# Gathers issued group by group, each group after the rows of the one before

## The chip, the cores and the metric

The kernel runs on one core of a Trainium2 chip. A core has TensorE (PE, matrix products; PEld in the profile is its weight load), VectorE (DVE), ScalarE (ACT), GpSimd (POOL), SyncE (SP) and 16 DMA engines. The metric is device time in microseconds (us) for one launch.

## The reference

A recommendation model's tower: 26 embedding tables are looked up for 2048 samples, all pairs of the 27 feature vectors of a sample are multiplied, and a three-layer perceptron takes the result.

```python
e = jnp.stack([tbl_0[ids[:, 0]], ..., tbl_25[ids[:, 25]]], axis=1)      # 2048 x 26 x 128
combined = jnp.concatenate([dense_output[:, None, :], embeddings], axis=1)
interactions = jnp.einsum('bfd,bgd->bfg', combined, combined)
iu, ju = jnp.triu_indices(F, k=1)
interactions_flat = interactions[:, iu, ju]
z = jnp.concatenate([dense_output, interactions_flat], axis=1)
h = jnp.concatenate([z, r_dense_output], axis=1)
h = jnp.maximum(h @ W_top1 + b_top1, 0.0)
h = jnp.maximum(h @ W_top2 + b_top2, 0.0)
y = h @ W_top3
```

## The kernel before

The batch of 2048 samples is worked in 8 duos of 256 samples, each of two tiles of 128. Ten small tables ("hot", 1000 or 1250 rows) stay in SBUF; their lookup is a product of a one-hot matrix, which DVE builds (L730), with the table on PE (L431). The other 16 tables (NG = 16) stay in HBM; their rows are fetched by POOL with an indirect DMA: one instruction (L354) fetches 128 rows of 512 bytes, those of one table for one tile, which is 64 KB. Four such gathers form a group n. There are TILES * NG / 4 = 64 groups (`T_GROUPS`), four for each tile and eight for each duo.

A group goes to slot n % 5 of the buffer `E` (`SLOTS` = 5). Its four gathers each add 16 to the semaphore `gathered_in[n % SLOTS]`, so a full group adds 64. PE waits for that (L412), turns the four blocks with four transposes into a PSUM bank (L415, the step "T" of group n), and ACT copies the bank into `ET` (L633, L642), where the pair products ("gram", L457) read it. A fill of a PSUM bank also frees the slot: POOL, ahead of group n, waits until group n - 5 has been turned (L352). Beyond that wait and the two on the index loads (L347, L350) POOL issues its gathers one after the other, and has nothing else to do after its first instructions (L339 to L343).

Every engine runs its own instructions in order. The order of the steps is written out once (`STEPS`, `steps_of`): in half h (one tile) PE does the grams of the tile before, then the half's turns spread among hot products and perceptron parts (L500 to L518). PE, ACT and DVE walk the same list. After the last turn stand the grams of the last tile, the turning of its pair products (L468 to L485) and the perceptron of the last duo.

At the start SP loads the first indices (L376), then the tables for ACT and DVE to split into two parts (L369, L601, L736, L741); DMAs of SP run on queue q1, those of ACT (identifier loads, L322, and dense rows) on q10, and the gathers of POOL on q0.

Of the kernel before, what the change touches and what calls it, by code (L numbers as in the profile page):

```python
# [14 lines left out]
def dlrm_program(nc, dense_pairs, dense_rows, gather_idx, hot_idx, gathered, small, W1_dense, W1_pairs,  # L15
# [20 lines left out]
    SLOTS = 5  # L36
# [155 lines left out]
    def feature_and_tile(n, i):  # L192

        return (4 * n + i) % NG, (4 * n + i) // NG
# [8 lines left out]
    with ctx:  # L203
# [9 lines left out]
        def sems(name, n):  # L213
            return [sem(f"{name}{i}") for i in range(n)]
# [65 lines left out]
        gathered_in = sems("gathered_in", SLOTS)  # L280
# [19 lines left out]
        def wait_full(eng, fill):  # L300
            bank, _, filled = PLACE[fill]
            eng.wait_ge(bank_full[bank], filled)
            return psB[bank], bank_out[bank]
# [32 lines left out]
        @block.gpsimd  # L336
        def _(pool):
            for k in K_KINDS:
                nc.gpsimd.iota(row_int[:, ROW_BASE[k]:ROW_BASE[k] + k], pattern=[[1, k]], base=0,  # L339
                               channel_multiplier=k).then_inc(row_int_ready, 1)  # L340
            nc.gpsimd.memset(ident[:, :], 0.0).then_inc(zeroed, 1)
            pool.wait_ge(zeroed, 1)
            nc.gpsimd.affine_select(out=ident[:, :], in_=ident[:, :], compare_op=ALU.not_equal,  # L343
                                    fill=1.0, base=0, pattern=[[-1, P]],
                                    channel_multiplier=1).then_inc(ident_ready, 1)
            pool.wait_ge(ident_ready, 1)
            pool.wait_ge(gidx_in[0], 16)  # L347
            for n in range(T_GROUPS):
                if n == FIRST // 4:
                    pool.wait_ge(gidx_in[1], 16)  # L350
                if n >= SLOTS:
                    wait_full(pool, ("T", n - SLOTS))  # L352
                for i in range(4):
                    nc.gpsimd.indirect_dma_start(  # L354
                        E[:, n % SLOTS, i, :], None, gathered[feature_and_tile(n, i)[0]],
                        bass.IndirectOffsetOnAxis(ap=gidx[:, 4 * n + i:4 * n + i + 1], axis=0),
                    ).then_inc(gathered_in[n % SLOTS], 16)
# [547 lines left out]
```

## Time and profile before

| | us |
|---|---|
| median of 3 runs | 392.62 (392.41 to 394.51) |
| profiled execution | 392.04 |
| its span, first to last instruction | 390.2 |
| busy: PE, DVE, POOL, ACT | 359.3, 271.5, 244.2, 146.4 |

The profile is of one execution. Busy time is the time in which an engine had an instruction recorded; idle time is shown with what ended it, its releaser. "issue" is time in which the engine waited for nothing that the profile shows. A DMA shows twice: as the instruction that issues it, on an engine, and as packets on a queue later. A packet is counted in the window in which it starts.

### The profile page before, as it was taken

How to read it: one execution, taken by the hardware profiler on the slowest of the kernel's cores; microseconds unless marked ns; L12 is line 12 of the kernel's file. 1: busy time of each engine (PE TensorE's matmuls, PEld its weight loads, DVE VectorE, ACT ScalarE, POOL GpSimd, SP SyncE). 2: the span in 40 equal slices, each digit the busy share in tenths (PEclk: the TensorE clock that was granted, in tenths of full speed). 3: DMA queues.
4: the chain of work that ended last, by engine and by line, in shares of the span. 5: the costliest groups of instructions: out<-in, count | busy, mean ns of one | idle time of the engine just before them, and what ended most of it. 6: DMA issues, size and time to landing. Idle time of an engine off the chain costs nothing.

```text
span 390.2 us, 10182 instructions
## 1 busy us (share of the span) xinstructions
PE 359.3 (92%) x4392; PEld 338.8 (87%) x4392; DVE 271.5 (70%) x365; ACT 146.4 (38%) x355; POOL 244.2 (63%) x264
## 2 busy tenths in 40 slices
PE   0877789978999999999999999999999999999997
PEld 0766689968998899998998899998998999999976
DVE  2999978896757877586757967486775957663141
ACT  3766333742333423353324432343323413334341
POOL 5777727777767757675776757575675757673000
PEclk9999999999999999999999999999999999999999
DMA  6999643422424323232224213232223313211000
GB/s 182 257 254 245 218 130 101 122 75 57 106 72 114 84 61 83 82 97 69 79 79 123 83 50 101 84 94 77 70 83 93 94 47 103 61 50 34 13 3 0
DMA packets 19776, 37.38 MB, mean 96 GB/s; under 512 B 5931, under 2 KB 8627, under 8 KB 19733
## 3 DMA queue, kind: packets, MB, share of 16 engines
q0 software_dynamic: 8192, 16.79, 16.1%
q1 hardware_dynamic: 5492, 9.85, 9.4%
q10 hardware_dynamic: 6048, 10.10, 8.4%
q8 instruction: 35, 0.57, 0.6%
q14 instruction: 9, 0.07, 0.1%
HBM read 36.71 MB, written 0.01 MB: 94 GB/s over the span
## 4 chain that ended last, share of the span: by engine, by line
PE 62%; DVE 30%; DMA 3%; issue 2%; ACT 2%; SPq 1%; DVEq 0%
PE psB L431 26%; DVE one_hot L730 21%; PE psB L506 9%; PE psG L457 8%; PE psB L513 7%; PE psB L415 5%; PE psB L500 3%; DMA ET<-tbl 3%; DVE ZH L560 2%; DVE tab_lo L741 2%; PE psB L518 2%; DVE Zp L785 1%; DVE S L777 1%; DVE tab_lo L736 1%; PE psB L468 1%
## 5 line engine op out<-in xcount | busy, mean ns | idle before, releaser
L354 POOL DMA_INDIRECT E<-tbl,gidx x256 | 243.3, 950 | 110.5 <-issue 74.1
L730 DVE TENSOR_TENSOR one_hot<-oidx,psR 125x1024 fp32r<-125x1024 int32 (+1 forms) x176 | 199.9, 1168 | 57.0 <-PE psB L431 52.8
L431 PE MATMUL psB<-one_hot,tab_hi 125*128 125x256 f32 x672 | 120.1, 299 | 12.7 <-ACT tab_hi L601 9.2
L431 PE MATMUL psB<-one_hot,tab_lo 125*128 125x256 f32 x672 | 111.2, 286 | 4.3 <-DVE tab_lo L741 2.9
L431 PEld LDWEIGHTS psB<-one_hot,tab_hi 125*128 125x128 f32 x672 | 94.3, 193 | 18.3 <-issue 12.5
L431 PEld LDWEIGHTS psB<-one_hot,tab_lo 125*128 125x128 f32 x672 | 93.6, 192 | 6.1 <-DVE tab_lo L741 4.2
L457 PE MATMUL psG<-ET 128*52 128x52 f32 x2048 | 56.2, 213 | 8.8 <-DVE S L777 6.7
L633 ACT COPY ET<-psB 128x512 f32<-128x512 f32 x64 | 41.7, 652 | 58.2 <-PE psB L415 58.2
L457 PEld LDWEIGHTS psG<-ET 128*52 128x52 f32 x2048 | 52.1, 128 | 12.9 <-DVE S L777 9.6
L653 ACT COPY ET<-psB 128x256 f32<-128x256 f32 x80 | 27.5, 404 | 41.4 <-PE psB L431 41.4
L662 ACT COPY S<-psG 116x208 f32<-116x208 f32 x64 | 21.3, 333 | 55.0 <-PE psG L457 52.4
L777 DVE COPY_PREDICATED S<-second,psG 116x208 f32<-116x208 int32 x64 | 24.2, 388 | 25.0 <-ACT S L662 25.0
L415 PE MATMUL psB<-ident,E 128*128 128x128 f32 x256 | 38.5, 272 | 0.9 <-DVE w1d_lo L764 0.9
L506 PE MATMUL psB<-Zp,w1p_hi 128*128 128x256 f32 x192 | 35.8, 282 | 0.0
L513 PE MATMUL psB<-ZH,w 128*128 128x256 f32 x128 | 30.7, 384 | 0.0
L415 PEld LDWEIGHTS psB<-ident,E 128*128 128x128 f32 x256 | 29.6, 140 | 1.2 <-issue 1.1
L506 PEld LDWEIGHTS psB<-Zp,w1p_hi 128*128 128x128 f32 x192 | 29.6, 189 | 0.1
L506 PE MATMUL psB<-Zp,w1p_lo 128*128 128x256 f32 x96 | 27.1, 282 | 0.0
L513 PEld LDWEIGHTS psB<-ZH,w 128*128 128x128 f32 x128 | 23.1, 190 | 2.9
L592 ACT ACTIVATE ZH<-psB,b1s 128x256 f32<-128x256 f32 x16 | 7.6, 476 | 28.7 <-PE psB L506 28.7
L506 PEld LDWEIGHTS psB<-Zp,w1p_lo 128*128 128x128 f32 x96 | 18.2, 190 | 0.0
L594 DVE TENSOR_SCALAR ZH<-psB,b1s 128x256 f32<-128x256 f32 x16 | 7.7, 482 | 11.9 <-PE psB L506 11.9
(55 smaller groups left out, 207.0 us busy)
## 6 DMA issues: line engine op xcount, KB each, us to landing
oidx<-hot_idx ACTq DMA_DIRECT2D x35, 256.0 KB
E<-tbl,gidx POOLq DMA_INDIRECT x256
ET<-tbl SPq DMA_DIRECT2D x3, 448.0 KB
oidx<-hot_idx SPq DMA_DIRECT2D x5, 256.0 KB
dense<-dense_pairs SPq DMA_DIRECT2D x8, 128.0 KB, 4.2
ZH<-tbl SPq DMA_DIRECT2D x2, 448.0 KB
S<-tbl SPq DMA_DIRECT2D x2, 448.0 KB
Zd<-dense_rows ACTq DMA_DIRECT2D x7, 128.0 KB, 2.4
```

The lines of the kernel that those rows point to most:

```text
L354: nc.gpsimd.indirect_dma_start(E[:, n % SLOTS, i, :], None, gathered[feature_and_tile(n, i)[0]], bass.IndirectOffsetOnAxis(ap=gidx[:, 4 * ...
L415: turned = nc.tensor.transpose(bank[:, i * P:(i + 1) * P], E[:, n % SLOTS, i, :], ident[:, :])
L431: product = nc.tensor.matmul(bank[:, t % 2 * DUO:(t % 2 + 1) * DUO], tab[0:ROWS_P, TABLE_BASE[t] + k0 + i, :], one_hot[0:ROWS_P, m % RING, ...
L457: gram = nc.tensor.matmul(psG[g % 2][q * LANE:q * LANE + M, a * M:(a + 1) * M], two[:, 0:M], two[:, PAIR:], start=True, stop=True)
L500: nc.tensor.matmul(bank[:, 0:DUO], w[:, cols], z[:, :], start=(w is w1d_hi and z is Zd_hi), stop=False)
L506: layer = nc.tensor.matmul(bank[:, 0:DUO], w[:, kp, cols], z[:, kp, :], start=False, stop=(kp == KP - 1 and w is w1p_lo))
L513: layer = nc.tensor.matmul(bank[:, 0:DUO], w2[:, q, cols], h1[:, q, :], start=(q == 0), stop=(q == M1 - 1))
L633: copied = nc.scalar.copy(features(tile, 1 + feature_and_tile(n, i)[0], many), bank[:, i * P:(i + many) * P].rearrange("p (f j h s) -> p f ...
L653: copied = nc.scalar.copy(features(2 * d + half, 1 + NG + first, many), psB[bank][:, 0:many * DUO].rearrange("p (f t j h s) -> p t f j h s ...
L662: nc.scalar.copy(gram_rows(d, i), gram_samples(g, 0)).then_inc(G_first[g % 2], 1)
L730: nc.vector.tensor_tensor(one_hot[0:ROWS_P, m % RING, 0:many], ids, rows, ALU.is_equal).then_inc(hot_full[m % RING], 1)
L777: nc.vector.copy_predicated(gram_rows(d, i), mine, gram_samples(g, 1)).then_inc(G_out[g % 2], 1)
```

## The change

Ahead of each group but the first POOL waits until the semaphore of the preceding group's slot has the full count for that use of the slot, which its four gathers give when their rows have landed. Nothing else changes: the same gathers, the same slots, and the wait for the freed slot behind the new one.

```diff
             for n in range(T_GROUPS):
                 if n == FIRST // 4:
                     pool.wait_ge(gidx_in[1], 16)
+                if n:
+                    pool.wait_ge(gathered_in[(n - 1) % SLOTS], 64 * ((n - 1) // SLOTS + 1))
                 if n >= SLOTS:
                     wait_full(pool, ("T", n - SLOTS))
                 for i in range(4):
```

## Rows read from the trace of the kernel before

**Rows 1.** The page: engines' busy time; the gathers' group (busy, mean ns | idle, releaser).
```profile
PE 359.3 (92%) x4392; PEld 338.8 (87%) x4392; DVE 271.5 (70%) x365; ACT 146.4 (38%) x355; POOL 244.2 (63%) x264
...
L354 POOL DMA_INDIRECT E<-tbl,gidx x256 | 243.3, 950 | 110.5 <-issue 74.1
```
**Rows 2.** Windows: length, busy PE PEld DVE ACT POOL, granted clock, DMA share, GB/s.
```profile
0.00:14.00 14.00, 3.81 (x16) 3.54 (x17) 6.75 (x10) 5.49 (x7) 9.05 (x17) 1.00 0.80 203
...
45.00:89.04 44.04, 37.10 (x554) 35.63 (x554) 39.46 (x52) 18.73 (x48) 28.74 (x31) 1.00 0.42 131
...
223.29:268.02 44.73, 43.73 (x549) 41.89 (x550) 31.74 (x43) 15.39 (x40) 30.21 (x33) 1.00 0.30 83
...
367.20:390.20 23.00, 20.46 (x238) 16.82 (x236) 6.50 (x17) 6.58 (x19) 0.00 (x0) 1.00 0.02 7
```
**Rows 3.** Timeline of POOL: start, duration, instruction, idle time before it and releaser.
```profile
59.88 0.94 POOL L354 DMA_INDIRECT E<-tbl,gidx  x1 [0.30 <-issue]
...
311.02 0.94 POOL L354 DMA_INDIRECT E<-tbl,gidx  x1 [0.30 <-issue]
...
314.76 0.95 POOL L354 DMA_INDIRECT E<-tbl,gidx  x1 [0.30 <-issue]
318.75 0.94 POOL L354 DMA_INDIRECT E<-tbl,gidx  x1 [3.04 <-PE psB L415]
...
337.48 0.94 POOL L354 DMA_INDIRECT E<-tbl,gidx  x1 [0.30 <-issue]
...
354.50 0.95 POOL L354 DMA_INDIRECT E<-tbl,gidx  x1 [0.30 <-issue]
```
**Rows 4.** Waits of POOL and PE: who, for whom, total us, times, longest.
```profile
POOL E L354 <- PE psB L415: 34.7, 12, 6.5
...
PE psB L431 <- ACT tab_hi L601: 9.2, 1, 9.2
...
PE psB L415 <- DVE w1d_lo L764: 0.9, 1, 0.9
```
**Rows 5.** Gather packets, MB, share, in 61.5:62.1, 316.3:317, 340.2:341, 357.2:357.8 us.
```profile
q0 software_dynamic: 32, 0.07, 34.5%
...
q0 software_dynamic: 32, 0.07, 32.1%
...
q0 software_dynamic: 2, 0.00, 3.6%
...
q0 software_dynamic: 2, 0.00, 4.8%
```
**Rows 6.** DMA view: q0 in 0:15 us, q1 in 1.7:2.2, the index load's landing.
```profile
q0 software_dynamic: 154, 0.33, 9.1%
...
q1 hardware_dynamic: 144, 0.02, 21.7%
...
gidx<-gather_idx SPq DMA_DIRECT2D x1, 16.0 KB, 1.7
```
**Rows 7.** Timeline of the start: the index load's issue, the first and fourth gather.
```profile
0.74 0.41 SPq L376 DMA_DIRECT2D gidx<-gather_idx  x1
...
3.36 1.10 POOL L354 DMA_INDIRECT E<-tbl,gidx  x1 [1.71 <-DMA gidx<-gather_idx]
...
7.26 0.94 POOL L354 DMA_INDIRECT E<-tbl,gidx  x1 [0.30 <-issue]
```
**Rows 8.** Timeline of PE at the start: start, duration, instruction, count.
```profile
12.40 1.05 PE L431 MATMUL psB<-one_hot,tab_hi 125*128 125x256 f32 x4
...
17.10 0.64 PE L431 MATMUL psB<-one_hot,tab_hi 125*128 125x256 f32 x4
```
**Rows 9.** Timeline of PE: three of its 64 turns, the last the last.
```profile
317.87 0.60 PE L415 MATMUL psB<-ident,E 128*128 128x128 f32 x4
...
321.63 0.60 PE L415 MATMUL psB<-ident,E 128*128 128x128 f32 x4
...
367.23 0.60 PE L415 MATMUL psB<-ident,E 128*128 128x128 f32 x4
```

## The prediction

> **What bounds the kernel now.** I read the page first. TensorE (PE) is busy for 92% of the span and GpSimd (POOL) for 63% [rows 1]. A share over the whole span hides the stages, so next come the windows, cut at the kernel's own period. Two tiles (one duo) take 44.73 us, and in that time PE is busy for 43.73 us at a granted clock of 1.00, so PE is the bound, with a DMA share of 0.30 [rows 2]. One duo has eight groups of gathers, so PE asks for a group every 44.73 / 8 = 5.59 us.
>
> The change touches POOL, whose 63% looks comfortable and is not. In the timeline, the first and the fourth gather of a group start at 311.02 and 314.76 us, so they follow each other at 1.25 us: 0.95 us of record and 0.30 us of gap, which the view calls issue [rows 3]. That gap isn't room, since it stands between any two gathers with nothing to wait for. A group so takes POOL 4 x 1.25 = 5.0 us, and eight groups 40.0 of 44.73 us. The true slack is 4.73 us in a duo, or 0.59 us for a group. The list of waits agrees: of POOL's 110.5 us of idle time ahead of gathers, 74.1 us is issue, and only 34.7 us, in 12 pieces, is time in which POOL waits for PE to free a slot [rows 1, 4]. PE never waits for rows: the line that turns a group (L415) has one wait of 0.9 us, for VectorE (DVE), and none for a transfer; the last gather starts at 354.50 us and its group is turned at 367.23 us [rows 3, 4, 9].
>
> **The change, step by step.** It adds 63 waits on POOL and moves or removes nothing. Everything queued behind such a wait on POOL is gathers, and the one who waits for those is PE, then ScalarE (ACT), which takes what PE turned. Before, the landing of group n-1 lay beside the issue of group n. Now it stands between them. The new period of a group is issue + landing + wake.
>
> Issue: from the start of the first record to the end of the fourth, 314.76 + 0.95 - 311.02 = 4.69 us [rows 3].
>
> Landing: 32 packets on queue q0 carry one gather (16 of data, 16 that count). For the fourth gather of a group I read how long after the record's end the last of them ran. Three cases: of a record that ends at 315.71 all 32 packets run within 316.3 to 317.0, the last 1.2 us later; of one that ends at 338.42 the last two run within 340.2 to 341.0, about 2.5 us later; of one that ends at 355.45 the last two run within 357.2 to 357.8, 2.3 us later, though no other gather is in flight [rows 3, 5]. Over the 55 groups whose fourth record starts at 59.88 us or later (the first has its 32 packets within 61.5 to 62.1; the last is the one just named) the last packet stands at 1.14 to 3.12 us, mean 1.79; without the first seven, which still meet the loads of the start, the median is 1.43 and the mean 1.77 [rows 3, 5]. A sum over many groups needs the mean, 1.77 us. From the last packet to the count that a wait sees is a little more: the index load has all its 144 packets started by 2.2 us, and its landing is 1.7 us after its issue at 0.74, so at 2.44; I take 0.3 us [rows 6, 7].
>
> Wake: after a turn that ends at 317.87 + 0.60 = 318.47 us POOL's record starts at 318.75, 0.28 us later; I take 0.26, since the end of a PE record is modelled and includes its drain [rows 3, 9]. The far bound is the index load: it landed at 2.44 and the first gather started at 3.36, 0.92 us later [rows 6, 7]. The first is nearer, because it is the same instruction in the same loop.
>
> Period: 4.69 + 1.77 + 0.30 + 0.26 = 7.02 us, against PE's 5.59 us. So each group costs 1.4 us more than PE needs, POOL sets the pace, and the five slots can't help: they are a stock, and a stock helps only until it is used up.
>
> Now the start. Early on the DMA engines are nearly full (share 0.80 in the first 14 us), and rows land late there: q0 has run 154 packets by 15 us, so group 0, which has 128, is just through; I put its landing at 14.9, about 6.7 us after its fourth record ended at 8.20 [rows 2, 6, 7]. Groups 1 to 5 each take 4.69 us and between 2.3 and 7.0 us for landing, count and wake: the share is 0.42 after 45 us [rows 2]. With five groups at 7.0 group 5 lands at 49.9, with five at 11.7 at 73.4; I take the middle, 61.5, because about half of these groups meet the full engines. From here on PE, which asks for a group every 5.59 us, follows POOL.
>
> Group 63 then lands at 61.5 + 58 x 7.02 = 468.7 us. Behind its turn stand 390.20 - 367.23 = 22.97 us of work with PE busy for 20.46 us, none of it changed [rows 2, 9]. Span: 491.7 us. The profiled execution took 392.04 us with a span of 390.2, so 1.84 us lies around the span: 493.5 us. That execution stands 0.58 us under the median of 392.62, so the median should come to **494 us**.
>
> What the stages do meanwhile: PE has 8 x 7.02 - 43.73 = 12.4 us of idle time in a duo, and DVE with 31.74 us busy and ACT with 15.39 are further from the bound than now [rows 2]. The identifier loads that ACT issues come in step with PE's work and still meet some fourth gathers; the mean of 1.77 holds such meetings at about the present rate.
>
> **Rivals.**
> *Landings without their tail.* If gathers no longer queue behind each other and collisions vanish, a landing is 1.2 + 0.3: the period is 6.45 us and the time 61.5 + 58 x 6.45 + 24.8 = 460 us (24.8 is the tail and what lies around the span). For it: fewer gathers are in flight. Against: the late packets after 355.45 had no later gather to queue with [rows 3, 5]. Chance 0.07.
> *The shortest landing for all.* If each wait ends with the last packet at the least seen, 1.14 us, and the count costs nothing, the period is 4.69 + 1.14 + 0.26 = 6.09 us and the time 61.5 + 58 x 6.09 + 24.8 = 440 us [rows 3, 5]. Against: the mean over the 55 groups, and the count's 0.3 us. Chance 0.02. The Trainium skill ("DMA: Bandwidth & Descriptors", Anatomy of one DMA) speaks for this one: it prices a DMA issued from GpSimd at a fixed 2.0 us plus its bytes over 436 GB/s, as an estimate 2.15 us for 64 KB, and counted from the record's start that is 1.2 us after its end, for a time of some 443 us. By this rule the trace disagrees, as even the quick gather that ended at 315.71 needs 1.2 us to its last packet and the count comes on top.
> *A slow wake.* With 0.92 us for each wake the period is 7.68 us and the time 532 us. For it: the only wait of POOL on a transfer took that [rows 6, 7]. Against: that gather was the first, and its record was longer too (1.10 us against 0.94) [rows 7]. Chance 0.07.
> *PE loses its clock.* Its one long idle piece now is 9.2 us at the start [rows 4]; with the change it would idle some 3 us ahead of many turns (two of them stand at 317.87 and 321.63, and 7.0 - 3.8 = 3.2) [rows 9]. From 0 to 14 us the granted clock reads 1.00, so 2.4 GHz, but four matmuls on L431 take 1.05 us at 12.40 us, against 0.64 at 17.10 [rows 2, 8], so something is slow after a long idle time. Chance 0.05. It decides only when it adds over 12.4 us to PE's 43.73 in a duo; with half of PE's work at half speed a duo takes 65.6 us and the time is about 61.5 + 7.25 x 65.6 + 24.8 = 562 us. The Trainium skill ("TensorE: Matmul & The Clock Gate", HAM oscillation) tells of a kernel whose PE fell back to the lower clock in each wait for a DMA; no run here shows that.
> *Not slower.* The wait costs POOL under 0.59 us because rows land about when the record ends. Then PE keeps the pace, and the start gains: 24 gathers no longer sit beside the table loads that PE awaits for 9.2 us [rows 4]. In the first 15 us q0 has 9.1% of the DMA engines' time [rows 6], so about a tenth of that wait, 1 us, comes off: 391 us. Against: the gather whose record ended at 315.71 had all its 32 packets after 316.3 [rows 3, 5]. Chance 0.02, decided at 0.59 us.
> *It does nothing.* A wait that is fulfilled at once leaves 392 us. The value is 64 for each use of a slot, which all four gathers must give, so against. Chance 0.02.
>
> **How the numbers follow.** The forecast has 0.75. Its own range: a mean landing between 1.43 (median) and 2.2 makes the period 6.68 to 7.45, and group 5 at 49.9 or 73.4 shifts all by 12; that is 462 to 531 with both at one end, and some 470 to 520 as they fall. Taking in most of the two rivals beside it, the range is 460 to 530. Within 0.5% of 392.6 is about what a measurement of this kernel can tell from no change: faster 0.02, same 0.02, slower 0.96.
>
> **What would show it.** In the changed profile: POOL's idle time at L354 put down to the gathers' transfers, 63 times about 2.3 us, in place of waits for PE; PE L415 waiting for rows, some 100 us in all; a duo of about 56 us in the windows; group 63's turn near 469 us and 23 us behind it. A period near 6.2 or 7.7 would put the error in the landing or the wake; matmuls that stretch would mean the clock; a PE that waits for nothing at L415 would upset it all.

## The result and the profile after

The changed kernel takes 483.92 us (median of 10 runs, 481.77 to 486.62) against 392.5 us for the kernel before, a ratio of 1.232 (95% interval 1.229 to 1.235). The prediction was 494 us, from 460 to 530. The profiled execution took 485.61 us with a span of 483.8, so 1.81 us lies around the span.

The page of the changed kernel: busy times, the granted clock in 40 slices (tenths), the chain that ended last by engine, the gathers' and the turns' groups, and the gathers' issues with their median landing. Two lines are added ahead of them in the code, so L354 is L356 here and L415 is L417.

```profile
PE 392.8 (81%) x4392; PEld 365.9 (76%) x4392; DVE 274.1 (57%) x365; ACT 146.6 (30%) x355; POOL 243.9 (50%) x264
...
PEclk9999978979898998989988899989999799998799
...
POOL 42%; issue 34%; PE 5%; DMA 4%; DVE 0%; POOLq 0%; ACT 0%
...
L356 POOL DMA_INDIRECT E<-tbl,gidx x256 | 243.0, 949 | 214.6 <-DMA E<-tbl,gidx 152.1
...
L417 PE MATMUL psB<-ident,E 128*128 128x128 f32 x256 | 45.3, 305 | 67.9 <-DMA E<-tbl,gidx 67.9
...
E<-tbl,gidx POOLq DMA_INDIRECT x256, 2.5
```

The work is the same: POOL is busy for 243.9 us as before, PE has as many matmuls. What is new is whom they wait for. POOL's idle time ahead of gathers goes from 110.5 us [rows 1] to 214.6, and 152.1 us of that now ends with the gathers' own landing. The chain that ended last ran through PE and DVE; now POOL and its waits make up three quarters of it ("issue" in this chain is for the most part the time between a fourth gather and the next group, which the view does not tie to a transfer). The granted clock, 1.00 before, has gaps. The list of waits, POOL's and PE's:

```profile
POOL E L356 <- DMA E<-tbl,gidx: 152.1, 62, 7.0
POOL E L356 <- issue: 60.8, 193, 2.3
...
PE psB L417 <- DMA E<-tbl,gidx: 67.9, 31, 4.4
```

POOL's waits for a freed slot (34.7 us in [rows 4]) are gone, and in their place stand 62 waits of 2.45 us in the mean. PE, which never waited for rows, does so for 67.9 us. The timeline of POOL shows one quick group, ahead of it and behind it the wait:

```profile
366.76 0.94 POOL L356 DMA_INDIRECT E<-tbl,gidx  x1 [1.74 <-DMA E<-tbl,gidx]
368.00 0.94 POOL L356 DMA_INDIRECT E<-tbl,gidx  x1 [0.31 <-issue]
369.25 0.94 POOL L356 DMA_INDIRECT E<-tbl,gidx  x1 [0.30 <-issue]
370.50 0.94 POOL L356 DMA_INDIRECT E<-tbl,gidx  x1 [0.30 <-issue]
373.17 0.94 POOL L356 DMA_INDIRECT E<-tbl,gidx  x1 [1.72 <-DMA E<-tbl,gidx]
```

From 366.76 to 370.50 + 0.94 is 4.68 us of issue, and the next group starts 1.73 us after that: 6.41 us in place of the 5.0 of [rows 3]. PE's side of the same moment:

```profile
372.95 0.66 PE L417 MATMUL psB<-ident,E 128*128 128x128 f32 x4 [2.93 <-DMA E<-tbl,gidx]
...
460.81 0.60 PE L417 MATMUL psB<-ident,E 128*128 128x128 f32 x4
```

PE stood for 2.93 us and turned the group 0.22 us before POOL went on. The last turn starts at 460.81 us, and 483.8 - 460.81 = 22.99 us follow. Windows, one of a duo in the middle (from one turn to the eighth behind it) and one ahead of the last turn, with the columns of [rows 2]:

```profile
226.34:282.29 55.95, 48.56 (x551) 45.80 (x550) 32.10 (x43) 15.38 (x40) 29.81 (x32) 0.91 0.25 67
...
446.07:460.80 14.73, 10.38 (x58) 9.49 (x57) 0.97 (x2) 2.84 (x5) 7.54 (x8) 0.77 0.14 40
```

A duo takes 55.95 us instead of 44.73. In it PE is busy for 48.56 us with the same matmuls that took 43.73 before, since its clock was granted for 0.91 of the time.

### The profile page after: what moved, and what is told of

Read it like the earlier page. It is cut to its first block, busy times and chain, and to the rows that moved or that the text cites. A ratio compares the mean times of both kernels' runs of the same rounds, so it can differ in the third digit from the quotient of the medians.

```text
span 483.8 us, 10240 instructions
## 1 busy us (share of the span) xinstructions
PE 392.8 (81%) x4392; PEld 365.9 (76%) x4392; DVE 274.1 (57%) x365; ACT 146.6 (30%) x355; POOL 243.9 (50%) x264
## 4 chain that ended last, share of the span: by engine, by line
POOL 42%; issue 34%; PE 5%; DMA 4%; DVE 0%; POOLq 0%; ACT 0%
POOL E L356 42%; DMA E<-tbl,gidx 4%; PE psB L515 2%; PE psB L508 1%; PE psG L459 1%; PE psB L502 0%; PE psB L520 0%; PE psB L417 0%; PE psB L487 0%; PE psB L470 0%; POOLq L302 0%; DVE ZH L562 0%; PE psB L484 0%; DVE h L596 0%; DVE S L779 0%
## 5 line engine op out<-in xcount | busy, mean ns | idle before, releaser
L356 POOL DMA_INDIRECT E<-tbl,gidx x256 | 243.0, 949 | 214.6 <-DMA E<-tbl,gidx 152.1
L433 PE MATMUL psB<-one_hot,tab_hi 125*128 125x256 f32 x672 | 130.4, 319 | 12.1 <-ACT tab_hi L603 9.2
L433 PE MATMUL psB<-one_hot,tab_lo 125*128 125x256 f32 x672 | 119.4, 302 | 3.9 <-DVE tab_lo L743 2.8
L433 PEld LDWEIGHTS psB<-one_hot,tab_hi 125*128 125x128 f32 x672 | 104.0, 212 | 17.5 <-issue 12.4
L433 PEld LDWEIGHTS psB<-one_hot,tab_lo 125*128 125x128 f32 x672 | 102.7, 210 | 5.4 <-DVE tab_lo L743 4.1
L417 PE MATMUL psB<-ident,E 128*128 128x128 f32 x256 | 45.3, 305 | 67.9 <-DMA E<-tbl,gidx 67.9
L417 PEld LDWEIGHTS psB<-ident,E 128*128 128x128 f32 x256 | 31.2, 153 | 74.8 <-DMA E<-tbl,gidx 74.5
L459 PE MATMUL psG<-ET 128*52 128x52 f32 x2048 | 57.2, 215 | 4.6 <-DVE S L779 2.9
L459 PEld LDWEIGHTS psG<-ET 128*52 128x52 f32 x2048 | 53.1, 130 | 8.8 <-DVE S L779 5.8
L664 ACT COPY S<-psG 116x208 f32<-116x208 f32 x64 | 21.3, 333 | 56.1 <-PE psG L459 56.1
L515 PE MATMUL psB<-ZH,w 128*128 128x256 f32 x128 | 32.0, 396 | 0.0
(55 smaller groups left out, 214.6 us busy)
```

The lines of the kernel that those rows point to most:

```text
L356: nc.gpsimd.indirect_dma_start(E[:, n % SLOTS, i, :], None, gathered[feature_and_tile(n, i)[0]], bass.IndirectOffsetOnAxis(ap=gidx[:, 4 * ...
L417: turned = nc.tensor.transpose(bank[:, i * P:(i + 1) * P], E[:, n % SLOTS, i, :], ident[:, :])
L433: product = nc.tensor.matmul(bank[:, t % 2 * DUO:(t % 2 + 1) * DUO], tab[0:ROWS_P, TABLE_BASE[t] + k0 + i, :], one_hot[0:ROWS_P, m % RING, ...
L459: gram = nc.tensor.matmul(psG[g % 2][q * LANE:q * LANE + M, a * M:(a + 1) * M], two[:, 0:M], two[:, PAIR:], start=True, stop=True)
L515: layer = nc.tensor.matmul(bank[:, 0:DUO], w2[:, q, cols], h1[:, q, :], start=(q == 0), stop=(q == M1 - 1))
L664: nc.scalar.copy(gram_rows(d, i), gram_samples(g, 0)).then_inc(G_first[g % 2], 1)
```

## The experiments

**One group further back.** There are 62 waits in place of 63, and what they wait for is moved.

```diff
-                if n:
-                    pool.wait_ge(gathered_in[(n - 1) % SLOTS], 64 * ((n - 1) // SLOTS + 1))
+                if n >= 2:
+                    pool.wait_ge(gathered_in[(n - 2) % SLOTS], 64 * ((n - 2) // SLOTS + 1))
```

> 62 waits stay, but each asks for the rows of group n-2 instead of n-1. Theory A (POOL's chain issue + landing + wake is exposed): group n-2's rows land about 1.6 to 3 us after its fourth record, and POOL needs 5.0 us for group n-1 in the meantime, so the waits are fulfilled when they are reached, POOL keeps its 1.25 us between gathers, and the time is that of the kernel before, 391 to 394 us. Rival B (a wait on a transfer's semaphore costs POOL something by itself, or the queued gathers do): 62 waits at 1.45 us, so about 480 us.

Measured: 393.06 us, ratio 0.998 (0.996 to 1.000). POOL's waits in this kernel:

```profile
POOL E L356 <- issue: 73.2, 238, 0.8
POOL E L356 <- PE psB L417: 30.0, 13, 3.0
POOL E L356 <- DMA E<-tbl,gidx: 6.5, 4, 2.2
```

Four of 62 waits held POOL at all, for 6.5 us, and the slot waits are back. A wait as such costs nothing that can be measured; the price is the landing that it lays bare. Theory A stands, B falls.

**Every second, every fourth group.** A dose below the full one; the diff is that of the first, and the second has `n % 4` in place of `n % 2`.

```diff
-                if n:
+                if n and n % 2 == 0:
```

> The wait stands ahead of every second group only (31 waits). Theory A: two groups take 4.69 + 0.30 + 4.69 + 1.81 + 0.32 = 11.8 us, 5.91 for each against PE's 5.59, so POOL still sets the pace by a little; group 5 lands near 49 us, group 63 near 49 + 58 x 5.91 = 392, and with the 23 us behind it and 1.8 around the span that is 412 to 422 us. Rival B (so much for each wait, whatever PE needs): half of the 91 us, 438 us.

> The wait stands ahead of every fourth group only (15 waits). Theory A: four groups take 4 x 4.99 - 0.30 + 1.81 + 0.32 = 21.8 us against 22.36 us that PE needs for four, so PE is the bound again and the five slots cover what is left: 392 to 397 us. Rival B (so much for each wait): 392.5 + 15 x 1.45 = 414 us.

Measured: 427.81 us (ratio 1.085, 1.081 to 1.090) for every second group, 393.17 us (ratio 0.999, 0.996 to 1.001) for every fourth. So the price is not proportional to the number of waits: 63, 31 and 15 of them cost 91, 34 and 0 us. With 15 waits POOL still stands 38.7 us for landings, and PE never for rows, since four groups (21.8 us expected, 22.05 with this trace's landings and wakes) are within PE's 22.36. The 427.81 lies above the 412 to 422 expected: in the trace a group takes 6.06 us from group 5 on in place of 5.91, because the landings waited for came to 2.02 us in the mean, not 1.81, and the wakes to 0.40, not 0.32, and group 5 begins late, at 44.4 us, and lands at 53.3 in place of 49.

```profile
POOL E L356 <- DMA E<-tbl,gidx: 82.1, 30, 7.3
...
PE psB L417 <- DMA E<-tbl,gidx: 29.7, 20, 4.6
```

(every second group) and

```profile
POOL E L356 <- DMA E<-tbl,gidx: 38.7, 14, 7.5
```

(every fourth; its list of PE's waits has no line for rows).

**The start alone, and all but the start.** The diff is that of the first; the second has `n >= 9`.

```diff
-                if n:
+                if 0 < n < 9:
```

> The waits stand ahead of groups 1 to 8 only. Theory A: the start alone; PE turns group 8 some 13 us later than in the kernel before (84.15 against 71.28 us in the two traces), after that POOL is free and PE, which has no slack, keeps that lag: 403 to 408 us. A rival in which the start is made good later, because PE has 1 us of slack in a duo or POOL runs ahead: under 400 us.

> The waits stand ahead of groups 9 to 63 only, so the start is that of the kernel before. Theory A: POOL begins group 9 at 56 us as before and then needs 6.83 us for each: group 63 lands at 56.1 + 54 x 6.83 + 6.5 = 431 us, and the time is 431 + 23 + 1.8 = 456 us (452 to 462). PE's lead of about 12 us at group 9 is used up first and isn't lost time. Rival B (91 us shared out over 63 waits): 392.5 + 55 x 1.45 = 472 us.

Measured: 407.83 us (ratio 1.033, 1.029 to 1.037) and 464.49 us (ratio 1.183, 1.178 to 1.188). The eight waits of the start cost 14 us, since the rows land late there and PE never gets the time back; the 55 others cost 71 us. The second is 2.5 us above its range: group 9 began at 59.95 us, not 56.1, and the mean landing from group 16 on was 1.88 us here. The late begin is not the new wait, since the rows of group 8 had landed 3.85 us before; POOL stood for the slot of group 4, which PE turned at 58.57 us in this execution and at 55.25 in the kernel before. PE's and POOL's timelines of this kernel:

```profile
58.57 0.60 PE L417 MATMUL psB<-ident,E 128*128 128x128 f32 x4
...
59.95 0.94 POOL L356 DMA_INDIRECT E<-tbl,gidx  x1 [8.31 <-PE psB L417]
```

PE's first turn was 2.0 us later too (27.19 against 25.21 us); why this start was slower isn't shown. 14 + 71 is a little under 91; a likely reason is that in the second kernel PE first lives on the groups that stand ready in the slots (its first wait for rows ends at 129.14 us, ahead of group 18's turn).

**A wait ahead of each gather.** A dose above the full one.

```diff
                 for i in range(4):
+                    if i:
+                        pool.wait_ge(gathered_in[n % SLOTS], 64 * (n // SLOTS) + 16 * i)
```

> Besides the wait ahead of each group every gather waits for the rows of the gather before it, so the exposed landing and wake come four times in a group. Theory A: a gather takes 0.94 + 1.6 to 1.8 + 0.26 = 2.9 to 3.0 us, a group 11.6 to 12.3, the 24 gathers of the crowded start some 105 us, so 105 + 58 x 12 + 25 = 780 to 850 us. A rival in which the landing is long because four gathers are in flight together: a lone gather lands within 1.0 us, a group takes 9 us, about 630 us.

Measured, as a single execution: 802.93 us. The timeline of POOL:

```profile
502.65 0.94 POOL L358 DMA_INDIRECT E<-tbl,gidx  x1 [1.82 <-DMA E<-tbl,gidx]
505.37 0.94 POOL L358 DMA_INDIRECT E<-tbl,gidx  x1 [1.77 <-DMA E<-tbl,gidx]
```

These gathers follow each other at 2.72 us in place of 1.25; in the mean from group 16 on it is 2.91. A gather that flies alone needs the same 1.5 us to land as a quick fourth of a group (1.77 with the wake of 0.26), so what the wait lays bare is the latency of one gather and not a queue of four.

**Does PE's work or clock matter?** First less work on PE, in the changed kernel and in the one before.

```diff
-                for tab in (tab_hi, tab_lo):
+                tabs = (tab_hi, tab_lo) if d < 2 else (tab_hi,)
+                for tab in tabs:
...
-                            stop=(k0 + i == TABLE_K[t] - 1 and tab is tab_lo))
+                            stop=(k0 + i == TABLE_K[t] - 1 and tab is tabs[-1]))
```

> The changed kernel, but from the third duo on PE leaves out the products with the low part of the hot tables, some 10 us of PE work in each duo, so the lookups are rounded. Theory A (POOL sets the pace): the time stays at 481 to 486 us. Rival C (PE, by its work or by its lowered clock, sets part of it): it falls by 10 us or more.

> The kernel before with the same products left out from the third duo on. PE is its bound, so it falls where the changed kernel stays: PE's need drops from 44.7 to some 34.6 us a duo, and POOL without the waits needs 40.0 us (eight groups of 5.0), so from the third duo on it is POOL that sets the pace at 5.0 us a group: 392.5 - 6 x 4.7 = 364 us (360 to 372). If POOL had more room than its 5.0 us for a group say, it would fall to 340 us or less.

Measured: 481.97 us for the changed kernel with less work (2 us under the 483.92 of the full one), 358.75 us for the kernel before (ratio 0.913, 0.910 to 0.915). PE is the bound before the change and no longer after it. The second number is the real width of POOL's path without the waits: the window 200 to 240.04 us of that kernel has eight groups (32 gathers) in 40 us, which are the 5.0 us a group of the prediction's first part.

```profile
200.00:240.04 40.04, 34.37 (x481) 32.33 (x483) 33.07 (x47) 15.22 (x41) 30.28 (x32) 1.00 0.35 94
```

It came out under the 360 to 372 expected. I had counted only the slack of six duos; the last group now lands at 332.8 us and is turned at once, so the 8.9 us that it lay ready before its turn (landed 358.4, turned 367.2 in the trace before) are gained too.

Then more work on PE: eight transposes of the identity into the turn's own bank ahead of each wait for rows.

```diff
+                bank, full = wait_empty(pe, ("T", n))
+                if n >= 8:
+                    for i in range(8):
+                        nc.tensor.transpose(bank[:, i % 4 * P:(i % 4 + 1) * P], ident[:, :], ident[:, :])
                 pe.wait_ge(gathered_in[n % SLOTS], 64 * (n // SLOTS + 1))
-                bank, full = wait_empty(pe, ("T", n))
```

> The changed kernel, and from group 8 on PE does eight more transposes of the identity into the turn's own bank ahead of each wait for rows (they are overwritten by the turn): 56 x 8 x 0.11 = some 50 us of PE work more. Theory A (PE follows POOL and has room): the time stays at 482 to 487 us, and PE's granted clock rises above 0.929. Rival C (PE's lowered clock, or PE's own work, sets part of the time): it grows by 15 to 50 us, or falls if the clock comes back and was what cost.

Measured: 491.63 us, 7.7 us more, with the clock at 0.965. That is in neither of the two ranges. The clock rose as expected, and yet the time grew, by less than the 50 us of work. The trace put it on the landing: issue and wake of a group were the same, and the mean landing of the fourth gathers went from 1.81 to 1.97 us (groups 16 to 62).

**What makes a landing long.** So the landing had to be taken apart, which was also the term that the prediction had too large. In the trace of the changed kernel the fourth gathers of groups 9 to 63 fall into two kinds: 37 land within 1.9 us of their record's end, 18 later. In 17 of the 18 something else ran on the DMA engines while they flew: packets of ACT's queue (13 of them), or one packet of 16 KB by which an engine's instructions are fetched (7 of them; three have both). The last one, group 56 at 1.99 us, came just behind a fetch. Among the 37 no fetch ran beside the gather's own packets. Eleven of them did meet packets of ACT's queue, but 45 at most, where a whole identifier load has 144. Three windows show it, of 32 packets each: group 14, group 12, group 13 (their fourth records end at 124.31, 108.06 and 115.80 us, and they land 1.48, 2.78 and 2.86 us later).

```profile
q0 software_dynamic: 32, 0.07, 30.2%
...
q10 hardware_dynamic: 137, 0.25, 40.0%
q0 software_dynamic: 32, 0.07, 12.8%
...
q0 software_dynamic: 32, 0.07, 10.9%
q8 instruction: 1, 0.02, 4.2%
```

The windows are 124.9 to 125.6, 108.4 to 110.55 and 116.1 to 118.2 us: alone, the gather is through in 0.7 us; beside an identifier load of 256 KB (q10) it needs 2.2; beside one fetch (q8) most packets are as quick, and the last one of data comes 0.8 us behind the one ahead of it. It starts at 117.59 us, when the fetch, which began at 116.18 and took 1.42 us, is about through. The first test makes the loads small.

```diff
         def load_oidx(queue, n):
             d, first = n // HOT_FILLS, n % HOT_FILLS * 2
             many = min(2, NS - first)
+            if d >= 2:
+                queue.dma_start(oidx[:, n % ID_RING, 0, 0:16],
+                                hot_idx[d, first * DUO:first * DUO + 16].partition_broadcast(P)
+                                ).then_inc(oidx_in[n % ID_RING], 16)
+                return
```

> The changed kernel, but from the third duo on an identifier load brings 64 bytes for each partition instead of 2 KB, so the hot lookups of these duos use old identifiers. It tests the landing, the term that came out at 1.81 us instead of 2.07. Theory A: what stands above the quick landing of 1.5 us is mostly fourth gathers that meet an identifier load on the DMA engines; without them the mean landing from the third duo on falls to about 1.55 and the time by 48 x 0.2 = 10 us, to 472 to 477 us. A rival in which the tail comes from something else (one engine of the 16 that is late): the time stays within 2 us of 484.

Measured: 476.49 us, within the range of theory A. The mean landing from group 16 on is 1.67 us, and of the six late gathers left five had a fetch beside them and the sixth (group 32, 1.94 us) came just behind one. That settles a part of the tail: the large loads cost 7 us, and the fetches stay. No run takes those away, so their part rests on the traces alone.

Then the same small loads with the fill, to see where its 8 us come from.

> The filled kernel (eight more transposes for each turn from group 8 on) with the identifier loads of 64 bytes for each partition from the third duo on, so those lookups use old identifiers. It settles why the fill took the time from 484 to 492 us. Theory D: the fill moves PE's work, and with it ACT's identifier loads, to moments at which more fourth gathers meet them (in the two traces 19 of 47 fourth gathers against 14); without the loads the fill costs nothing beside the kernel that has only the small loads, 476.5 us: 473 to 479 us. Rival C (PE's own work or clock is on the path): the 8 us of the fill stay, 482 to 486 us.

Measured: 483.86 us. Theory D, as I had put it, falls: the 8 us stayed. The trace says why its test was a bad one. Six of the 11 late gathers had met a *small* load: in the window 130.1 to 131.0 us the loads' packets are many (of 64 bytes each, so 0.00 MB), and gather packets of 4 KB, which alone take 0.16 to 0.44 us in this trace, took up to 0.87 us beside them.

```profile
q0 software_dynamic: 21, 0.03, 12.1%
q10 hardware_dynamic: 54, 0.00, 3.0%
```

So it isn't a load's bytes alone that delay a gather. What the trace sorts by is how much of a load starts between the end of the record and the landing: the nine fourth gathers that had all 144 packets of one landed after 1.83 to 3.45 us, the thirteen that had fewer after 1.51 to 1.65. In the kernel without the fill nine met a small load too, but none a whole one (101 packets at most), and eight of them landed within 1.78 us; the ninth had a fetch as well. So the last kernel takes the loads away from the filled one.

```diff
         def load_next_oidx(queue, n):
+            if n // HOT_FILLS >= 2:
+                return
...
-                if c in FILL_FIRST:
+                if c in FILL_FIRST and d < 2:
```

> The filled kernel with no identifier load at all from the third duo on (DVE goes on with old identifiers there). In the trace of the filled kernel with 64-byte loads six of 11 late fourth gathers still met a load, 144 packets of it, and their own packets took 0.8 us instead of 0.16; in the one without the fill only one of six did. So the loads had been made small, not taken away. Theory D (the fill costs nothing on PE; it shifts what meets the fourth gathers): without loads only the instruction fetches are left, the mean landing from group 16 on falls from 1.80 to 1.60 to 1.68, and the time to 472 to 477 us. Rival C (the fill's PE work or clock costs 8 us): 482 to 486 us.

Measured: 476.71 us, in the range of D and 5 us below that of C. Four late gathers are left of 55, all with a fetch beside them; the mean landing is 1.67 us, or 1.61 without these four. In the window of the same place PE is now nearly always busy, at the full clock, and the time is that of the kernel with idle gaps and no fill:

```profile
226.34:282.29 55.95, 55.11 (x651) 53.05 (x650) 34.77 (x45) 16.67 (x43) 32.44 (x35) 1.00 0.17 46
```

So some 50 us of PE work more, and a clock of 1.00 in place of 0.91 there, change nothing that can be seen. With the loads gone the fill's 8 us are gone, so they went, as far as these runs show, through what met the fourth gathers. Fetches have a part in it: in the trace of the filled kernel 10 of the 55 fourth gathers ran beside one, in the changed kernel's 7. One comparison is missing: a kernel without loads and without the fill was not run, and the 476.49 us beside which 476.71 stands still has its small loads.

## Why the prediction was right, and where it was off

**Who sets the pace.** Right. The argument was that POOL's busy share of 63% hides a slack of only 0.59 us a group, and that a landing and a wake are longer than that. The kernel before with less PE work runs at the 5.0 us a group, the kernel with the wait two groups back keeps its time, and with every fourth wait, where four groups need less than PE's 22.36 us, nothing is lost.

**Issue and wake.** Issue came out to the hundredth, and so did the usual wake. Issue is 4.70 us in the mean of groups 16 to 62. The wake taken from POOL's waits for PE, 0.26 us, is the wake from a transfer's count too, in 43 of these 47 groups; the rival with 0.92 us for each wake falls. It isn't wholly wrong: in every tenth group (13, 23, 33, 43, 53) the wake is 0.96 us, at the same groups in the kernels with the fill and with the small loads. I found no transfer that explains it, so it stays open. It adds 0.06 us to the mean.

**Landing.** This is the term of the sum that was mis-sized. It was 1.77 + 0.30 = 2.07 us, the mean of the kernel before, and it measured 1.81 (groups 16 to 62; the quickest 1.45). The step that failed is the sentence that meetings would go on "at about the present rate": the meetings are what the tail is made of, in step with PE's and ACT's work, and a change of pace shifts them, here to fewer: of the 55 fourth gathers of groups 9 to 63, 27 landed after more than 1.9 us in the kernel before, and 18 in this one. The rival without any tail (1.5 us, 460 us) is not reached either: even without loads the mean is 1.67, and 1.61 without the four that met a fetch. The last group's gather, which stood in the prediction as late "though no other gather is in flight" [rows 5], is of the kind that the experiments put down to fetches: in the window 355.45 to 358.4 us of the kernel before, one ran beside its 32 packets.

```profile
q8 instruction: 1, 0.02, 2.9%
```

**The sum.** Group 5 landed at 60.7 us (61.5 forecast). That it came so near is luck: 61.5 was the middle of a stretch from 49.9 to 73.4. And 58 groups at 6.90 us instead of 7.02 bring group 63 to 460.7 us, 8.0 us before the 468.7 forecast. The tail measured 22.99 us (22.97), and 1.81 us lie around the span. Of the 8 us that the profiled execution came earlier, 0.8 are the start and 7.1 the period: the landing's 0.26 us for each group from 16 on, less 0.06 for the slow wakes and less the longer landings of groups 8 to 15, 2.38 us in the mean.

**The clock.** The rival's mechanism came true and its price did not. Ahead of group 62's turn PE stood for 4.35 us; the windows 448 to 454.3 us, 454.3 to 458 and 461 to 463, and what PE did in the second and the third:

```profile
448.00:454.30 6.30, 1.98 (x17) 1.77 (x15) 0.48 (x1) 1.13 (x2) 3.77 (x4) 0.94 0.14 42
454.30:458.00 3.70, 3.67 (x17) 3.67 (x18) 0.00 (x0) 0.62 (x1) 2.83 (x3) 0.50 0.12 35
...
461.00:463.00 2.00, 2.00 (x12) 1.58 (x10) 0.00 (x0) 1.05 (x2) 0.00 (x0) 1.00 0.21 66
```

```profile
454.33 1.12 PE L417 MATMUL psB<-ident,E 128*128 128x128 f32 x4 [4.35 <-DMA E<-tbl,gidx]
...
457.81 3.17 PE L515 MATMUL psB<-ZH,w 128*128 128x256 f32 x8
...
461.25 1.89 PE L515 MATMUL psB<-ZH,w 128*128 128x256 f32 x8
```

The granted clock behind the wait is 0.50, the lower level of 1.2 GHz, and eight matmuls take 3.17 us there and 1.89 at the full clock of 2.4 GHz. The Trainium skill ("TensorE: Matmul & The Clock Gate", HAM oscillation) tells of a PE that falls to its lower clock in waits for a DMA, and this trace agrees. The forecast said that the clock decides only above 12.4 us of PE time in a duo. It took 48.56 - 43.73 = 4.8 us, so the idle time ahead of the turns paid for it. It also explains why PE waits 67.9 us in all and not the 100 that I expected: part of its idle time has become slower matmuls, for which its busy time rose by 392.8 - 359.3 = 33.5 us.

**Not slower, or no effect.** Both fall. The start gained nothing: the first turn stands at 25.13 us against 25.21 before.

## What to carry to other kernels

An engine that issues transfers has no slack in its idle share where the gaps lie between any two issues: count the period of a unit of work, issue and gap together, against what the bound engine needs for it. A wait for the preceding transfer adds landing and wake to that period, and a ring of buffers ahead of it does not help, as it holds a stock and not a rate (with the wait, POOL no longer stands for a slot at all); the same wait one unit further back is free once a unit's issue is longer than a landing. Size a latency from the quickest case and from what it can meet on the DMA engines, since the meetings change with the pace.

## What the runs showed of the hardware that I had not expected

One fetch of instructions, a single packet of 16 KB, goes with a landing that is later by up to a microsecond and more (group 13 landed after 2.86 us, group 14 after 1.48): one packet of the gather comes late, and the wait is for all of them. This is read from traces, and not every fetch does it: two that began as the last data packets ran left 1.74 and 1.75 us (groups 12 and 24 of the last kernel). A load of only 64 bytes for each partition can do much the same when it runs whole beside a gather (1.83 to 2.67 us without a fetch): gather packets took up to 0.87 us beside it, and at most 0.44 alone. PE's lower clock came back in the middle of a kernel whose PE is busy for 81% of the span, after a wait of 4.35 us. POOL wakes 0.26 us after a count in nine groups of ten and 0.96 us in the tenth.
